# Layer 1's opening: own part buffers for batch 0's second half, low-rank products moved ahead, other fills around the rows of the maxima

**Profile.** One profiled execution on the slowest core, in us unless ns is written; L12 is line 12 of the kernel. 1 busy time (PEld: TensorE's weight loads), 2 busy tenths in 40 slices (PEclk: granted clock), 3 DMA queues, 4 the chain that ended last, 5 costly groups with the idle time before them and its releaser, 6 DMA issues. The chain is left out here.

```text
span 851.4 us, 11512 instructions
## 1 busy us (share of the span) xinstructions
PE 767.9 (90%) x3907; PEld 409.4 (48%) x3908; DVE 446.6 (52%) x1198; ACT 359.7 (42%) x565; POOL 115.4 (14%) x127
## 2 busy tenths in 40 slices
PE   5599999999999999999997879888998989989886
PEld 3222444444435556666665445434464445533675
DVE  2744554565435622222247676868765674662453
ACT  3389775685684012212223233444423442156030
POOL 0000000000000311111842411231011110022000
PEclk9699999999999999999999899989999999999999
DMA  7567207005107161111125870006300370000000
GB/s 217 148 204 223 93 26 209 27 25 149 38 26 247 43 198 46 43 45 46 32 84 169 251 201 2 1 27 187 110 1 3 106 216 1 2 1 26 14 12 26
DMA packets 51582, 75.01 MB, mean 88 GB/s; under 512 B 7607, under 2 KB 44763, under 8 KB 49227
## 3 DMA queue, kind: packets, MB, share of 16 engines
q1 hardware_dynamic: 49660, 69.26, 27.0%
q0 software_dynamic: 1872, 5.11, 2.2%
HBM read 46.57 MB, written 27.66 MB: 87 GB/s over the span
## 5 line engine op out<-in xcount | busy, mean ns | idle before, releaser
L656 PE MATMUL ps<-arena 128*128 128x256 f32 (+3 forms) x1084 | 326.7, 450 | 18.2 <-issue 2.9
L656 PEld LDWEIGHTS ps<-arena 128*128 128x128 f32 x1084 | 201.2, 195 | 106.6 <-issue 68.7
L970 ACT ACTIVATE arena<-ps 128x1024 f32<-128x1024 f32 x128 | 124.2, 1027 | 32.9 <-PE ps L711 32.6
L1067 ACT ACTIVATE arena<-ps 128x1024 f32<-128x1024 f32 (+3 forms) x128 | 82.9, 702 | 114.1 <-PE ps L903 114.0
L1450 DVE TENSOR_REDUCE arena<-ps 128x1 f32<-128x512 f32 (+3 forms) x176 | 100.4, 633 | 28.5 <-PE ps L881 27.6
L769 PE MATMUL ps<-arena 128*128 x184 | 86.5, 593 | 0.6 <-DVE arena L1177 0.6
L711 PE MATMUL ps<-arena 96*128 96x512 bf16 x256 | 71.4, 390 | 7.0 <-DMA arena<-q_stacks_dram 3.9
L1565 POOL TENSOR_SCALAR_AFFINE_SELECT arena<-arena 128x512 f32<-128x512 f32 x64 | 41.7, 652 | 253.3 <-ACT arena L1067 253.3
L725 PE MATMUL ps<-arena 128*32 128x512 f32 x512 | 69.6, 611 | 2.9 <-DVE arena L1223 2.7
L879 PE MATMUL ps<-arena 96*128 96x128 bf16 (+3 forms) x256 | 62.3, 303 | 9.6 <-DVE arena L1450 5.7
L648 PE MATMUL ps<-arena 128*128 128x128 f32 (+3 forms) x237 | 38.6, 302 | 23.3 <-DVE arena L1216 10.5
(11 more groups left out here) (153 smaller groups left out, 678.4 us busy)
## 6 DMA issues: line engine op xcount, KB each, us to landing
arena<-stacks_dram SPq DMA_DIRECT2D x16, 768.0 KB, 5.9
arena<-in_gate_up_proj SPq DMA_DIRECT2D x8, 1024.0 KB, 9.3
arena<-q_stacks_dram SPq DMA_DIRECT2D x8, 768.0 KB, 5.8
stacks_dram<-arena SPq DMA_DIRECT2D x16, 384.0 KB, 3.3
arena<-in_down_proj SPq DMA_DIRECT2D x8, 512.0 KB, 8.7
stacks_dram<-arena SPq DMA_DIRECT2D x16, 256.0 KB, 3.3
q_stacks_dram<-arena SPq DMA_DIRECT2D x8, 384.0 KB, 4.1
yg_dram<-arena SPq DMA_DIRECT2D x23, 128.0 KB, 1.7
```

The source lines that it names most:

```text
L656: last = nc.tensor.matmul(dst[0:rows, lo:hi], a, w, start=(n == 0), stop=(n == len(pairs) - 1))
L970: nc.scalar.activation(probs[:, 2 * p:2 * p + 2, :], ps[:, 2 * p:2 * p + 2, :], ACT.Exp)\
L1067: nc.scalar.activation(cprobs[:, i % 2, 2 * p:2 * p + 2, P * kt:S], ps[:, 2 * p:2 * p + 2, P * kt:S], ACT.Exp).then_inc(exp_done[p], 1)
```

**Starting point.**

| | before |
|---|---|
| median of 3 runs | 853.78 us (853.75 to 856.44) |
| span of the profiled execution | 851.4 us |
| PE busy | 767.9 us (90%) |
| DVE busy | 446.6 us (52%) |
| ACT busy | 359.7 us (42%) |
| POOL busy | 115.4 us (14%) |
| batch 0's first maximum, PE | 476.40 us from the start |
| batch 0's first attention scores, PE | 508.10 us |
| batch 1's first attention scores, PE | 560.27 us |

**Computes.**

```python
def _L1_attn_ref(x, W_qkv, b_qkv, W_out, b_out):
    qkv = x @ W_qkv.T + b_qkv            # 16 heads of 16
    ...
    scores = jnp.einsum('bnqd,bnkd->bnqk', q, k) * scale
    scores = jnp.where(causal, -jnp.inf, scores)
    attn = jax.nn.softmax(scores, axis=-1)
    out = jnp.einsum('bnqk,bnkd->bnqd', attn, v)
    ...
    return out @ W_out.T + b_out

def _L1_ffn_ref(x1, w_up_q, w_up_scale, b_up, w_up_lora_a, w_up_lora_b, ...):
    w_up = dequant4bit(w_up_q, w_up_scale).T
    y1 = x1 @ w_up + b_up + x1 @ w_up_lora_a @ w_up_lora_b
    x2 = jax.nn.relu(y1)
    w_down = dequant4bit(w_down_q, w_down_scale).T
    return x2 @ w_down + b_down + x2 @ w_down_lora_a @ w_down_lora_b

x = _layernorm(x + _L1_attn_ref(x, ...))
x = _layernorm(x + _L1_ffn_ref(x, ...))
```

**Change tried.** The third and fourth projections of batch 0 (the second half of the heads) get part buffers of their own, in space that `c_x3_t` and `y2` use only later, and the semaphore for stored parts is split by half. The low-rank products `Wul` and `Wdl` are no longer added by DVE straight from PSUM: ACT copies each into one of two buffers and Pool adds it. `Wu0 Wu1` stand ahead of batch 0's projections; the other `Wu`, all `Wd` and `Wul` ahead of batch 1's transposes `+cX`, `Wdl0 Wdl1` among the maxima, `Wdl2 Wdl3` around the rows of the maxima, and both `+cV` behind them. The first four attention slots hold no low-rank product any more, the 44 maxima of batch 1 are spread anew, and its `cm0` and `cM0` come about one slot earlier.

```diff
--- before.py
+++ after.py
@@ -78,11 +78,12 @@
 -Sg1 -R0 -Sg2 -Sg3 | -Su0 .F1 | +T0 | +T1 +T2 -Su1 | -Su2 | -Su3 .F2 | -D0 | -D1 |"""
 A_LAST = """.V0 -F3 | | -P0 | -P1 | | .F0 | -N0 | -N1 | -R0 | .F1 | | | | .F2 | | |"""
 A_END = """-F3 =Sg0 =Sg1 -P0 -P1 =Sg2 =Sg3 =Su0 -N0 -N1 =Su1 -R0 =Su2 RK0 =Su3 rs0 =D0 -Sg0 =D1 ID0 re0 -Sg1 -Su0 -Su1"""
-C_START = """Wb0 Wat0 Wat1 Wat2 *Sg2 *Sg3 *Su2 *Su3 Wq0 Wq1 Wq2 Wo0 cL0 cL1 cE0 *D0 *D1 cX0 cX1 +cL0 +cL1 cQ0 cQ1 cK0 cQ2
-cK1 cQ3 cK2 cV0 cK3 cV1 +cE0 Wu0 Wu1 Wu2 Wu3 +cX0 +cX1 +cQ0 +cK0 m m m m +cQ1 +cK1 m m m m m m +cQ2 +cK2 m m m m m m
-+cQ3 +cK3 m m m m m m m m m m m m m m m m m m Wd0 m m Wd1 m m Wd2 m m Wd3 m m m m cm0 +cV0 cM0 +cV1"""
-C_FIRST = """Wul0 Wdl0 +m +m | Wul1 Wdl1 +m +m +m | Wul2 Wdl2 +m +m +m | Wul3 Wdl3 +m +m +m | .cF0 +m +m | +m +m +m +m | +m +m +m +m
-| +m +m +m +m | .cF1 +m +m | +m +m +m +m | +m +m +m +m | +m +m +m +m +m | .cF2 +m +m +m +m | +cm0 +cM0 | >cL0 | >cL1 >cE0 |"""
+C_START = """Wb0 Wat0 Wat1 Wat2 *Sg2 *Sg3 *Su2 *Su3 Wq0 Wq1 Wq2 Wo0 cL0 cL1 cE0 *D0 *D1 cX0 cX1 Wu0 Wu1 +cL0 +cL1 cQ0 cQ1
+cK0 cQ2 cK1 cQ3 cK2 cV0 cK3 cV1 +cE0 Wu2 Wu3 Wul0 Wul1 Wd0 Wd1 Wul2 Wul3 Wd2 Wd3 +cX0 +cX1 m m m m +cQ0 +cK0
+m m m m m m +cQ1 +cK1 m m m m m m +cQ2 +cK2 m m m m m m m +cQ3 +cK3 m m m Wdl0 m m m m Wdl1 m m m m m m m m m m m m m m
+cm0 Wdl2 Wdl3 cM0 +cV0 +cV1"""
+C_FIRST = """+m +m +m | +m +m +m +m | +m +m +m +m | +m +m +m +m | .cF0 +m +m +m | +m +m +m +m | +m +m +m +m
+| +m +m +m +m | .cF1 +m +m +m | +m +m +m +m | +m +m +m +m | +m +m +m | .cF2 +cm0 | +cM0 >cL0 | >cL1 >cE0 | |"""
 C_SECOND = """-cF3 +cX0 | -cP0 +cX1 +cQ0 | +cK0 -cP1 +cQ1 | +cK1 +cQ2 | .cF0 +cQ3 +cK2 =cO0 +cK3 | +cV0 +cV1 =cO1
 | -cN0 -cN1 -cH0 -cH1 >cL0 | -cH2 -cH3 >cL1 >cE0 +m +m +m +m -cH4 +m +m | .cF1 -cH5 +m +m -cH6 +m +m +m
 -cH7 +m | +m +m +m | +m +m +m -cD0 +m +m +m | +m +m -cD1 +m +m +m +m | .cF2 +m +m +m -cD2 +m +m | +m
@@ -322,8 +323,10 @@
         yrow = place([NT, C])
         c_x_t = place([NC_, S])
         c_a_t = place([NC_, S])
+        c_x3_at = top[0]
         c_x3_t = place([NC_, S])
         y2 = place([NT, C])
+        cparts_first = arena[:, c_x3_at + S:top[0]].bitcast(BF16).rearrange("p (a j n) -> p a j n", a=2, j=3)
         mneg = place([NT, NH])
         mparts = place([NT, 2, NH], BF16)
         m_t = place([S], BF16)
@@ -342,7 +345,11 @@
         qf += [place([S])]
         assert top[0] <= small_at, (top[0], small_at)
         top[0] = end_a
-
+        low_sum = [cattn, place([S])]
+
+        def cparts_of(b, i):
+
+            return cparts_first[:, i % 2] if b == 0 and i >= 2 else cparts[:, i % 2]
 
         qscr = nc.dram_tensor("q_stacks_dram", [B, 2, 6, P, S], BF16).ap()
         kscr = nc.dram_tensor("k_stack_dram", [B, 6, KV0 * HD, S], BF16).ap()
@@ -411,7 +418,8 @@
         gathered = [sem(f"rows_gathered{i}") for i in range(2)]
         x2_ready = sem("x2_ready")
         cparts_ready = sem("cparts_ready")
-        cs_scr = [sem(f"cparts_in_dram{i}") for i in range(2)]
+        cs_scr = [[sem(f"cparts_in_dram{i}{h}") for h in range(2)] for i in range(2)]
+        low_added = sem("low_rank_product_added")
         cs_stack = [[sem(f"cstacks_loaded{h}{i}") for i in range(2)] for h in range(2)]
         m_parts = sem("max_parts_ready")
         s_m = sem("max_rows_loaded")
@@ -484,6 +492,8 @@
             if step[:2] == OPENING:
                 return max_free[step[2] % WIDE]
             return unit_free[unit_no[step] % UNITS]
+
+        low_steps = [s for s in c_steps if s[0] in ("Wul", "Wdl")]
 
         block = ctx.enter_context(nc.Block())
         head0, headc = NT * HG, NT * HG
@@ -611,17 +621,17 @@
                     for j in range(3):
                         if of_k:
                             dst = cscr[b, 1, half, (0, 3, 5)[j]:(3, 5, 6)[j]]
-                            src = cparts[:, 1, 0:3 - j, :]
+                            src = cparts_of(b, i)[:, 0:3 - j, :]
                         else:
                             dst = cscr[b, 0, half, (0, 3, 5)[j]:(3, 5, 6)[j]]
-                            src = cparts[:, 0, j:j + 1, :].to_broadcast([P, 3 - j, S])
-                        sp.dma_start(dst.rearrange("r p n -> p r n"), src).then_inc(cs_scr[of_k], 16)
+                            src = cparts_of(b, i)[:, j:j + 1, :].to_broadcast([P, 3 - j, S])
+                        sp.dma_start(dst.rearrange("r p n -> p r n"), src).then_inc(cs_scr[of_k][half], 16)
                     if of_k:
                         if b >= 2 and half == 0:
 
                             sp.wait_ge(pv_done, head0 * B + headc * (b - 1))
                         for t, dst in ((0, cq_stack), (1, ck_stack)):
-                            sp.wait_ge(cs_scr[t], 48 * (2 * b + half + 1))
+                            sp.wait_ge(cs_scr[t][half], 48 * (b + 1))
                             sp.dma_start(dst[0:STACK, b % 2, NH // 2 * half:NH // 2 * (half + 1), :],
                                          cscr[b, t, half].rearrange("r (d h) n -> (r d) h n", d=HD))\
                               .then_inc(cs_stack[half][b % 2], 16)
@@ -923,6 +933,8 @@
                                      [(c_a_t[:, c, cols(2 * i + t)], w1_o[:, c, :]) for c in range(2)])
                                     for t in range(2)])
                 elif n == "cH":
+                    if b == 0 and i == 0:
+                        pe.wait_ge(low_added, len(low_steps))
                     consumed(pe, ("cN", b, 0))
                     consumed(pe, ("cN", b, 1))
                     products(step, [((P, 0, S), [(w_up[:, c, cols(i)], c_x3_t[:, c, :]) for c in range(2)])])
@@ -1028,6 +1040,12 @@
                     c, half = i // 2, i % 2
                     nc.scalar.activation(w_up[:, c, 512 * half:512 * half + 512], filled(act, step), copy)\
                       .then_inc(free_of(step), 1)
+                elif n in ("Wul", "Wdl"):
+                    k = low_steps.index(step)
+                    if k >= 2:
+                        act.wait_ge(low_added, k - 1)
+                    src = filled(act, step)
+                    nc.scalar.activation(low_sum[k % 2], src, copy).then_inc(free_of(step), 1)
                 elif n == "Wd":
                     nc.scalar.activation(w_dn[:, 2 * i:2 * i + 2, :].rearrange("p r n -> p (r n)"), filled(act, step), copy)\
                       .then_inc(free_of(step), 1)
@@ -1050,9 +1068,11 @@
                         act.wait_ge(cparts_ready, 4 * b + i - 1)
                     consumed(act, ("Wb", 0, 0))
                     act.wait_ge(bqk_ready, 1)
-                    if 4 * b + i >= 2:
-                        act.wait_ge(cs_scr[i % 2], 48 * ((4 * b + i) // 2))
-                    for dst in (qf[i % 2], cparts[:, i % 2, 0, :]):
+                    if b and i >= 2:
+                        act.wait_ge(cs_scr[i % 2][0], 48 * (b + 1))
+                    elif b:
+                        act.wait_ge(cs_scr[i % 2][0 if b == 1 else 1], 48 * b)
+                    for dst in (qf[i % 2], cparts_of(b, i)[:, 0, :]):
                         w = 2 * (i % 2) + i // 2
                         last = nc.scalar.activation(dst, src, ACT.Identity, bias=b_qk[:, w:w + 1],
                                                     scale=1.0 if i % 2 else 0.25)
@@ -1392,15 +1412,6 @@
                     nc.vector.tensor_copy(b_qk, src[:, 0:4]).then_inc(free_of(step), 1)
                     consumed(v, step)
                     nc.vector.tensor_scalar(b_qk[:, 0:2], b_qk[:, 0:2], 0.25, None, ALU.mult).then_inc(bqk_ready, 1)
-                elif n == "Wul":
-                    c, half = i // 2, i % 2
-                    consumed(v, ("Wu", 0, i))
-                    dst = w_up[:, c, 512 * half:512 * half + 512]
-                    nc.vector.tensor_tensor(dst, filled(v, step), dst, ALU.add).then_inc(free_of(step), 1)
-                elif n == "Wdl":
-                    consumed(v, ("Wd", 0, i))
-                    dst = w_dn[:, 2 * i:2 * i + 2, :].rearrange("p r n -> p (r n)")
-                    nc.vector.tensor_tensor(dst, filled(v, step), dst, ALU.add).then_inc(free_of(step), 1)
                 elif n == "cL":
 
                     tiles = x_sb[:, NT * b:NT * b + NT, :]
@@ -1420,9 +1431,10 @@
                     if i or b:
                         v.wait_ge(cparts_ready, 4 * b + i)
                     rest = cresid if b else cresid_first
-                    link(nc.vector.tensor_tensor(rest, qf[s], cparts[:, s, 0, :], ALU.subtract))
-                    link(nc.vector.tensor_copy(cparts[:, s, 1, :], rest))
-                    nc.vector.tensor_tensor(cparts[:, s, 2, :], rest, cparts[:, s, 1, :], ALU.subtract)\
+                    pt = cparts_of(b, i)
+                    link(nc.vector.tensor_tensor(rest, qf[s], pt[:, 0, :], ALU.subtract))
+                    link(nc.vector.tensor_copy(pt[:, 1, :], rest))
+                    nc.vector.tensor_tensor(pt[:, 2, :], rest, pt[:, 1, :], ALU.subtract)\
                       .then_inc(cparts_ready, 1)
```

(7 more changed lines are left out.)

**Outcome.** The edit hardly moved the run time (-0.37%).

The kernel after takes 850.99 us (median of 20 runs, 847.93 to 858.02), the kernel before 854.50 us in 20 runs beside it (852.56 to 856.44). The ratio is 0.9963, with a 95% interval of 0.9951 to 0.9975: faster by 0.37%, or 3.5 us, where 10 us were forecast.

A forecast was written before the change was run, and what follows sets the result against it. Where the change acts, the kernel was taken as bound by waits, then DVE and PE together, then PE. Terms 4 + 5 + 1.5 + 2 = 12.5 us, less 2.5 for overlap, gave 10 us: 844 us, range 838.5 to 850.

The forecast's parts named there:

- The part buffers: Opening: with its own part buffers, the eviction of batch 0's third projection starts about 2 to 3 us earlier.
- The opening's net gain of 4 us: Opening: first maximum near 471.5 instead of 476.4, run of maxima not shorter, about 1 us perhaps lost; net about 4 us.
- this delay: Opening: rows of maxima load nearer to batch 1's stacks, which may lose about 1 us more.
- Batch 0's attention, 6.5 us: First four slots lose Wul and Wdl: up to 7.6 us, counted as 5; last slots lose maxima: 1.5 us.
- the exp, mask, product chain: Batch 0's attention: this chain becomes the limit once maxima move up, so 5 us is counted of up to 7.6.
- The rows of the maxima, 2 us: Hand-over to batch 1: PE waits 1.77 us for these rows, which now go out one slot earlier; about 2 us.
- Behind it nothing changes: After the hand-over to batch 1: nothing changes and PE is full, so the gains carry to the end.
- The strongest way to the other side: Opening fills hold the first maximum until about 478, clock low, attention slots chain-limited anyway: 857 us; slower by over 0.3%: 0.04.
- an overlap that it did not name: Whole kernel: 2.5 us taken off the 12.5 us sum for what overlaps, leaving 10 us.

**Why the prediction was wrong.**

**Main cause.** The change gained 9.6 us in batch 0's attention and gave 4.2 us of it back at once at the hand-over to batch 1, because the re-spread step list also moved Pool's gather of batch 3's rows ahead of the mask of batch 1's first slot. PE waited 3.71 us for that mask, and the distance from batch 1's first scores to its first product with the values grew from 4.3 to 8.5 us. With only the gather put back behind the mask the distance was 4.7 us and the kernel took 847.68 us instead of 850.99; with only the gather put ahead of it in the old kernel the distance was 8.55 us and the time 861.61 instead of 853.62 us.

**The part buffers: right.** The prediction said that the third projection's eviction would start 2 to 3 us earlier. Counted from ACT's eviction of batch 0's transposed input, as everything in the opening is here, it started 2.9 us earlier (8.7 us instead of 11.6). The buffers alone in the old kernel moved it by 3.6 us, batch 1's transposes by 2.9 us and the first maximum by 2.6 us.

**The opening's net gain of 4 us: wrong.** The forecast was a first maximum 4.9 us earlier and 4 us left of it. It came 3.3 us earlier, and at batch 0's first scores 0.1 us was left.

- Ahead of the first maximum the low-rank products were counted as if they only filled idle time. The four there took 5.6 us of PE, the first two 3.65 us behind an idle time of 1.83. With all eight left out, and the gather behind the mask, the first maximum came 1.9 us earlier than with them, and then waited for batch 1's stacks.
- The run of maxima took 0.9 us more (27.2 instead of 26.3 us). The products are not the reason, as it took 27.1 us without them; batch 1's first projection now stands among the maxima.
- From the last maximum to the first scores it took 2.4 us more (6.9 instead of 4.5). Pool's additions were counted as free, and the last two fell on DVE's two small operations between the last maximum and the rows, which took 2.26 us in place of 0.43. That is shown, but it is not the whole. With these additions moved, DVE's operations were short again and the stretch still took 6.6 us: the loads of the rows of the maxima, issued closer behind the stack loads, landed 4.2 us behind their issue instead of 2.2, and PE waited 1.90 us for them. The prediction had named this delay and allowed about 1 us for it. Without any low-rank product the stretch took 6.3 us; there PE was busy until the scores with the two value projections, which both stand behind the rows now, and which took 5.2 us at a low clock. How the 2.4 us divide among these was not separated.

All eight products together cost 3.5 us at the first scores: without them the kernel took 844.69 us instead of 847.68. The Trainium skill, page "SBUF — State Buffer", section "Who interferes with whom", describes the ports that VectorE and GpSimd share as an exclusive lock held for a whole instruction; the trace agrees, as DVE's operations ended 0.08 us behind the ends of Pool's additions, and with the additions moved they took 0.20 and 0.23 us. The trace of the kernel before had this already: a subtraction of DVE took 2.03 us beside two additions of Pool, and 0.69 by itself.

**Batch 0's attention, 6.5 us: right in kind, too small.** The low-rank products left the first slots and maxima took their place. The stretch fell from 52.2 to 42.6 us, 9.6 us. The forecast valued the products at 7.6 us at the full clock and took 5 of it, as it expected the exp, mask, product chain to become the limit. They had taken 9.0 us, as the first pair ran at a low clock; PE's busy time fell by 8.4 us and its idle time by 1.2, so the chain was not the limit that was feared.

**The rows of the maxima, 2 us: wrong.** The prediction said that they go out one slot earlier. Only DVE's step did; the step with PE's transposes and the load stands in the same slot in both lists. It came 3.8 us ahead of batch 1's first scores before and 4.2 us after, and PE waited 1.77 us for the rows, exactly as before.

**"Behind it nothing changes": wrong.** It was argued from PE and DVE; Pool's order in the same step list was not read. The strongest way to the other side was looked for in the opening too: a first maximum held until about 478 us and attention slots that gain nothing. Neither came.

**The sum.** The forecast was 12.5 us, less 2.5 for an overlap that it did not name. Measured, -0.1, -9.6 and +4.2 give -5.5 us; the rest of the profile is 1.1 us longer, and its stretches from 618 to 649 us and from 710 to 739 us have a granted clock of 0.94 where the kernel before has 1.00 in the same work. That leaves about 4.4 us, against 3.5 us by the medians. What sets those later falls of the clock is open.

**What to carry to other kernels.**

When one list gives the order for several engines, read a moved step on every engine that has a part in it, above all on the one that looks idle: Pool was busy 15% of the span, and one wait in its order held PE. Put an operation that waits for something late behind whatever the critical path needs from that engine. Work that is moved into a gap costs nothing only if the gap is PE's alone; see whether it needs a buffer that another engine must free, and beside what its new helper runs. And before a delay is removed, look for what would end the wait next: here it was the loads of the rows behind the stack loads, and of 1.8 us saved on DVE 0.3 reached PE.

**What the runs showed that was not expected.**

- Pool's addition of 512 columns (1.24 us) held up DVE's operations of 64 columns until it ended: 1.05 and 1.21 us in place of 0.20 and 0.23. DVE's maxima, which read PSUM, went on beside two other such additions: 21 of them took 11.72 us, and 11.58 us without the additions.
- Where PE idles 1.90 us just ahead of batch 0's first scores (Pool's last two additions later), the granted clock stands at 0.50 from 511 to 515 us, that is 1.2 of 2.4 GHz. In the kernel before, with an idle time of 1.57 us at that place, it was 0.61 in the same stretch, and in the kernel after, with 0.38 us, it was 1.00. The Trainium skill, page "TensorE: Matmul & The Clock Gate", Part 1, says that the throttled state is the default and that activity releases it; these falls behind idle time agree. The falls inside busy stretches later on (5.37 us for what took 3.67) are explained by nothing in these traces.
- Runs of one kernel spread more than most of the effects here. The kernel after spread over 10 us (847.93 to 858.02). The kernel before spread over 4 in the 20 runs beside it, but over 9 in 30 others (851.04 to 860.18; one more took 3887.3). The two slowest runs of the kernel after have a mean granted clock of 0.957 and 0.959, its fastest 0.970; the three slowest of the kernel before have 0.960 or 0.961.
